# The reciprocal deviation of a layernorm as one power on GpSimd

**Profile.** The page is one execution under the profiler, slowest core; times in us unless marked ns, Lnnn a source line. Parts: engine busy times, 40 slices in busy tenths (PEclk is TensorE's granted clock), DMA queues, the critical chain, the costliest instruction groups (busy, mean ns, idle before and its releaser), DMA issues. The chain is left out here.

```text
span 1233.4 us, 18083 instructions
## 1 busy us (share of the span) xinstructions
PE 904.6 (73%) x4673; PEld 623.6 (51%) x4673; DVE 1052.3 (85%) x2831; ACT 877.6 (71%) x1976; POOL 768.3 (62%) x809
## 2 busy tenths in 40 slices
PE   1315654667658998899888985478988877999990
PEld 1213343344435665666656662236656644677770
DVE  4599899999998889999999999999999999444430
ACT  0468778888878778887888887889999977321210
POOL 5878888888437756888788751187777100047775
PEclk9956677676768999999999996679999989999995
DMA  4465465454443223443334322455666313467730
GB/s 138 65 120 129 110 165 147 134 175 140 124 165 112 86 78 121 145 165 107 111 113 144 133 82 105 142 174 178 202 197 226 129 60 114 162 231 233 244 125 31
DMA packets 72489, 171.52 MB, mean 139 GB/s; under 512 B 19635, under 2 KB 26315, under 8 KB 72418
## 3 DMA queue, kind: packets, MB, share of 16 engines
q1 hardware_dynamic: 53602, 151.21, 38.8%
q0 software_dynamic: 18816, 19.51, 6.4%
HBM read 105.95 MB, written 71.03 MB: 143 GB/s over the span
## 5 line engine op out<-in xcount | busy, mean ns | idle before, releaser
L928 ACT ACTIVATE work<-x_in,minus_mean_rstd,rstd 128x128 f32<-128x128 f32 x588 | 235.1, 481 | 114.7 <-DVE minus_mean_rstd L1204 114.6
L842 POOL DMA_INDIRECT x_in<-in_x,gather_index x196 | 234.4, 1196 | 60.2 <-issue 59.0
L1007 ACT ACTIVATE h<-x,minus_mean_rstd,rstd 128x128 f32<-128x128 f32 x588 | 234.6, 483 | 0.0
L955 ACT ACTIVATE work<-work,minus_mean_rstd,rstd 128x128 f32<-128x128 f32 x588 | 234.3, 481 | 0.0
L1127 PE MATMUL ps<-h1T,UW 128*128 128x512 f32 x224 | 124.8, 690 | 79.9 <-DVE h1T L1290 79.9
L275 DVE BATCH_NORM_STATS2 stats<-x_in 128x6 f32<-128x256 f32 x336 | 141.3, 424 | 22.4 <-DMA x_in<-in_x,gather_index 22.1
L1095 PE MATMUL ps<-ident,h 128*128 128x128 f32 x392 | 64.7, 315 | 109.9 <-ACT h L1007 109.6
L881 POOL DMA_INDIRECT map_value<-slot_of_node_scratch,map_index x98 | 123.7, 1262 | 28.8 <-issue 28.8
L275 DVE BATCH_NORM_STATS2 stats<-work 128x6 f32<-128x256 f32 x336 | 140.5, 419 | 0.0
L865 POOL DMA_INDIRECT slot_of_node_scratch<-map_value,map_index x98 | 122.2, 1247 | 27.8 <-issue 27.3
L1044 PE MATMUL ps<-uT,W 128*128 128x512 f32 x224 | 99.9, 569 | 36.6 <-ACT hidden L941 28.0
(11 more groups left out here) (110 smaller groups left out, 1848.5 us busy)
## 6 DMA issues: line engine op xcount, KB each, us to landing
x_in<-in_x SPq DMA_DIRECT2D x56, 448.0 KB, 4.1
out<-y SPq DMA_DIRECT2D x56, 448.0 KB
key_row<-in_keys SPq DMA_DIRECT2D x28, 448.0 KB, 5.8
e_in<-in_e SPq DMA_DIRECT2D x14, 448.0 KB, 4.8
v_scratch<-v SPq DMA_DIRECT2D x14, 448.0 KB, 5.5
edge_part_scratch<-hidden SPq DMA_DIRECT2D x14, 448.0 KB, 6.3
h_src_scratch<-h SPq DMA_DIRECT2D x14, 448.0 KB
v_window<-v_scratch SPq DMA_DIRECT2D x14, 448.0 KB, 5.0
```

Source lines behind the costliest of these rows:

```text
L842: pool.indirect_dma_start(out=X[(s + 3) % 4][:, u, :], out_offset=None, in_=x, in_offset=bass.IndirectOffsetOnAxis(ap=IX[n % 2][:, u:u + 1 ...
L928: ins = act.activation(W[s % 4][:, u, :], X[s % 4][:, u, :], ACT.Relu, bias=nb[:, 0, u:u + 1], scale=rs[:, 0, u:u + 1])
L955: ins = act.activation(W[(s - 2) % 4][:, u, :], W[(s - 2) % 4][:, u, :], ACT.Identity, bias=nb[:, 1, u:u + 1], scale=rs[:, 1, u:u + 1])
L1007: ins = act.activation(H1[q % 2][:, u, :], Z[q % 4][:, u, :], ACT.Relu, bias=nb[:, 2, u:u + 1], scale=rs[:, 2, u:u + 1])
```

**Timings so far.**

- median of 3 runs: 1236.09 us (1235.67 to 1238.7)
- the profiled execution: 1235.22 us, span 1233.4 us
- VectorE (DVE) busy: 1052.3 us, 85%
- TensorE (PE) busy: 904.6 us, 73%
- ScalarE (ACT) busy: 877.6 us, 71%
- GpSimd (POOL) busy: 768.3 us, 62%

**Computes.**

```python
edge_index = jnp.stack([src, dst])
h = jnp.maximum(_layernorm(x, axis=-1), 0.0)
x = x + _L0_gnn_ref(h, edge_attr_128, src, dst, ...)   # ends in a layernorm too
h = jnp.maximum(_layernorm(x, axis=-1), 0.0)
x = x + _L1_gnn_ref(h, edge_index, edge_attr_128, ...)

def _layernorm(x, axis=-1, eps=1e-05):
    m = jnp.mean(x, axis=axis, keepdims=True)
    v = jnp.var(x, axis=axis, keepdims=True)
    return (x - m) / jnp.sqrt(v + eps)

def _L0_gnn_ref(h, e_ij, src, dst, W1, b1, W2, b2, gamma, beta):
    neigh = jax.ops.segment_sum(h[src], dst, num_segments=N)
    u = neigh + jax.ops.segment_sum(e_ij, dst, num_segments=N)
    out = jax.nn.relu(u @ W1 + b1) @ W2 + b2 + h
    normed = (out - mean) * jax.lax.rsqrt(var + LN_EPS)
    return normed * gamma + beta

def _L1_gnn_ref(nodes, edge_index, edge_features, mw1, mb1, uw1, ub1, uw2, ub2):
    messages = silu(concat([nodes[src], edge_features]) @ mw1 + mb1)
    aggregated = segment_sum(messages, dst)
    updated = silu(concat([nodes, aggregated]) @ uw1 + ub1) @ uw2 + ub2
    return nodes + updated
```

**Change tried.** The first guess by integer arithmetic and the three rounds of correction go. VectorE makes variance + eps at the start of the tick, into one of two tiles of its own; GpSimd raises it to the power -0.5 as the first instruction of its tick, against a constant tile; VectorE makes the shift after the first of the four statistics of the work tile. In the kernel before, the shift stood after the third.

```diff
@@ gpsimd
             def step(t):
                 s = t.s
+                if 0 <= s - 1 < NQ + 4:
+                    pool.wait_ge(var_done, t.at(lambda q: q + 1, 1))
+                    pool.tensor_tensor(RS[(s - 1) % 2][:], VAR[(s - 1) % 2][:], MHALF[:], ALU.pow).then_inc(rstd_done, 1)
                 if is_kind(s + 3, SRC, DST):
@@ vector
-                if k == 0:
-                    ins = dve.tensor_scalar(var, st[:, :, 0:G, 2], 1.0 / D, EPS, ALU.mult, ALU.add)
-                elif k == 1:
-                    ins = dve.tensor_scalar(r.bitcast(I32), var.bitcast(I32), -0.5, MAGIC, ALU.mult, ALU.add)
-                elif k < 11:
...
-                    if k % 3 == 2:
-                        ins = dve.tensor_tensor(a, r, r, ALU.mult)
-                    elif k % 3 == 0:
-                        ins = dve.scalar_tensor_tensor(out=b, in0=var, scalar=-0.5, in1=a, op0=ALU.mult, op1=ALU.mult)
-                    else:
-                        ins = dve.scalar_tensor_tensor(out=rs[:] if k == 10 else r, in0=b, scalar=1.5, in1=r,
-                                                       op0=ALU.add, op1=ALU.mult)
+                dve.tensor_scalar(VAR[(s - 1) % 2][:], ST[(s - 1) % 2][:, :, 0:G, 2], 1.0 / D, EPS, ALU.mult, ALU.add).then_inc(var_done, 1)
+
+            def minus_mean_rstd(t):
...
+                dve.wait_ge(rstd_done, t.at(lambda q: q + 1, 1))
+                dve.scalar_tensor_tensor(out=NB[(s - 1) % 2][:], in0=ST[(s - 1) % 2][:, :, 0:G, 1], scalar=-1.0,
+                                         in1=RS[(s - 1) % 2][:], op0=ALU.mult, op1=ALU.mult).then_inc(chain_done, 1)
...
                 for j in range(PAIRS):
                     if exists(s - 2):
                         stats = pair_stats(dve, ST[s % 2], 1, W[(s - 2) % 4], j)
-                    if j < 3:
-                        chain(t, 9 + j)
+                    if j == 0:
+                        minus_mean_rstd(t)
```

More of the change, by code:

```diff
@@ L42 @@
 FAR = 1 << 17
-MAGIC = 1597463007.0
-CHAIN = 12
 PAIRS = (G + 1) // 2
@@ L211, in gnn_program @@
         NB = [sb(f"minus_mean_rstd_{i}", [P, 3, G]) for i in range(2)]
-        CS = sb("chain", [P, 8, 3, G])
+        VAR = [sb(f"variance_{i}", [P, 3, G]) for i in range(2)]
         W1 = sb("W1", [P, HID])
@@ L217, in gnn_program @@
         B1 = sb("B1", [P, HC])
+        MHALF = sb("minus_half", [P, 3, G])
         RB = sb("relu_b1", [P, HC, P])
@@ L319, in gnn_program @@
         st_done = sem("st_done")
+        var_done = sem("variance_done")
+        rstd_done = sem("rstd_done")
         chain_done = sem("chain_done")
@@ L817, in _ @@
                 pool.memset(ST[t][:], 1.0)
+            pool.memset(MHALF[:], -0.5)
             pool.memset(FARI[:], FAR)
@@ L920, in step @@
                 if 0 <= s < NQ + 4:
-                    act.wait_ge(chain_done, t.at(lambda q: CHAIN * (q + 1)))
+                    act.wait_ge(chain_done, t.at(lambda q: q + 1))
                     rs, nb = RS[s % 2], NB[s % 2]
@@ L1171, in _, with variance @@
             setup_vector(dve)
-            def chain(t, k):
+            def variance(t):
                 s = t.s
@@ L1190, in chain @@
-                if k == 0:
-                    ins = dve.tensor_scalar(var, st[:, :, 0:G, 2], 1.0 / D, EPS, ALU.mult, ALU.add)
-                elif k == 1:
-                    ins = dve.tensor_scalar(r.bitcast(I32), var.bitcast(I32), -0.5, MAGIC, ALU.mult, ALU.add)
-                elif k < 11:
-                    if k % 3 == 2:
-                        ins = dve.tensor_tensor(a, r, r, ALU.mult)
-                    elif k % 3 == 0:
-                        ins = dve.scalar_tensor_tensor(out=b, in0=var, scalar=-0.5, in1=a, op0=ALU.mult, op1=ALU.mult)
-                    else:
-                        ins = dve.scalar_tensor_tensor(out=rs[:] if k == 10 else r, in0=b, scalar=1.5, in1=r,
-                                                       op0=ALU.add, op1=ALU.mult)
-                else:
-                    ins = dve.scalar_tensor_tensor(out=nb[:], in0=st[:, :, 0:G, 1], scalar=-1.0, in1=rs[:], op0=ALU.mult, op1=ALU.mult)
@@ L1205, in chain @@
-                ins.then_inc(chain_done, 1)
+                if s >= 2:
+                    dve.wait_ge(chain_done, t.at(lambda q: q, 1))
+                dve.wait_ge(st_done, t.at(lambda q: q + 1, 1))
+                if s >= 3:
+                    last = 7 if exists(s - 7) else 5 if exists(s - 5) else 3
+                    dve.wait_ge({7: h1_done, 5: n_done, 3: h_done}[last], t.at(lambda q: q + 1, last))
+                dve.tensor_scalar(VAR[(s - 1) % 2][:], ST[(s - 1) % 2][:, :, 0:G, 2], 1.0 / D, EPS, ALU.mult, ALU.add).then_inc(var_done, 1)
@@ L1207, in step @@
+            def minus_mean_rstd(t):
+                s = t.s
+                if not 0 <= s - 1 < NQ + 4:
+                    return
+                dve.wait_ge(rstd_done, t.at(lambda q: q + 1, 1))
+                dve.scalar_tensor_tensor(out=NB[(s - 1) % 2][:], in0=ST[(s - 1) % 2][:, :, 0:G, 1], scalar=-1.0,
+                                         in1=RS[(s - 1) % 2][:], op0=ALU.mult, op1=ALU.mult).then_inc(chain_done, 1)
             def step(t):
@@ L1209, in step @@
                 stats = None
-                chain(t, 0)
-                chain(t, 1)
-                chain(t, 2)
+                variance(t)
                 if exists(s):
@@ L1218, in step @@
                         stats = pair_stats(dve, ST[s % 2], 0, X[s % 4], j)
-                    chain(t, 3 + j)
                 if exists(s - 2):
@@ L1234, in step @@
                         dve.tensor_tensor(w[:], w[:], each(CR), ALU.add).then_inc(g_done, 1)
-                chain(t, 7)
                 if exists(s - 1):
@@ L1241, in step @@
                     dve.tensor_tensor(W[s % 4][:], W[s % 4][:], each(GM), ALU.mult).then_inc(mul_done, 1)
-                chain(t, 8)
                 if exists(s - 2):
```

**Forecast.** VectorE was taken to bound the ticks, but the power joins GpSimd, which lies behind: destination +77 us, source +64 us, other ticks -32 us make +109 us, 1345 us; less 20 us for transfers, 1325 us, range 1270 to 1370 us.

**Effect.** New time over old: 1.3084, so slower.

The changed kernel takes 1616.65 us (median of 4 runs, 1613.89 to 1623.72) where the kernel before takes 1235.88 us in the same session: ratio 1.3084, 95% interval 1.3035 to 1.3134. The forecast was 1325 us, with 1370 us as its upper end; the direction was right, the size was not.

The account below looks back on a forecast made before the run.

Parts of the forecast that it names:

- VectorE's saving: In each VectorE tick, ten small instructions fewer would save about 1.0 us; 88 ticks would give 85 us.
- two powers with their hand-over, estimated at 0.8 us each: Source stage, GpSimd: on top of a full 22 us pair, with the relu's 3 us; +4.6 us, 14 pairs, +64 us.
- the forecast 26.6 us for a pair of source ticks: Source stage: GpSimd already fills the 22 us pair; relu and two powers add 4.6 us, 14 pairs, +64 us.
- 17 us for the destination step: Destination stage, between two shifts: relu, gathers, sum and power take about 17 us in place of 10.5, 6.5 us more.
- The loop: Destination stage: next power waits for shift, relu, gathers and sum; +5.5 us per pair, 14 pairs, +77 us.
- the destination pair's other tick: Destination stage: the tick outside the 17 us step saves 1 us, leaving +5.5 us per pair.
- the other 32 ticks keep the gain, -32 us: Ticks outside the 14 source and 14 destination pairs: VectorE's saving of about 1.0 us each stays, -32 us.
- 20 us taken off because long transfers would shrink: Indirect transfers: the long ones may shrink when spread out, so 20 us came off the 1345 us sum.

**Why the prediction was right in direction and far too low in size.**

The prediction said that the kernel would take 1325 us, from 1236 us, within 1270 to 1370 us. It took 1616.65 us.

**The main cause of the result.** A power of 128 x 21 numbers on GpSimd takes 3.74 us, and each of the 88 ticks has one between VectorE's variance and VectorE's shift. With a product in its place, which takes 0.24 us, and nothing else changed, the kernel took 1381.98 us: 234.7 of the 380.8 us are the power's own length. It acts both ways: with a power that GpSimd makes and nobody waits for, and a one-instruction stand-in for it on VectorE, the kernel took 1410.71 us, 182.5 us more than with the stand-in alone (1228.22 us) and 205.9 us less than the changed kernel. So the power costs both as time of GpSimd and as a wait of VectorE. The second cause is its place in GpSimd's order: with the stand-in on VectorE, and nothing of this step on GpSimd, the kernel took 1228.22 us, so a short instruction behind seven transfers costs 153.8 us. Moved to after the third transfer, the product gave 1278.73 us. VectorE's saving (nine small instructions there, ten in the change) is the small rest: 1228.22 us against 1235.88 us in the session of the change. These are three steps of one way from kernel to kernel, so 234.7 + 153.8 - 7.7 = 380.8 us holds by construction and checks nothing; it says how large each step is when taken in this order.

**The step that failed: the price of the power.** The prediction put "two powers with their hand-over, estimated at 0.8 us each". It named no row for this, and the kernel before has no such operation; GpSimd's small copies there take 0.2 to 0.6 us. A power over 7 columns took 1.53 us and over 21 columns 3.74 us, so it costs about 158 ns for each column and 0.42 us besides. A product of the same tiles took 0.24 us. With some 3 us more for each power, the forecast 26.6 us for a pair of source ticks would have been about 33 us, and 17 us for the destination step about 20 us: 33.8 and 20.3 us were measured. The Trainium skill, GPSIMD Engine Reference, section 2.1 "Instruction dispatch", says that a TENSOR_TENSOR, the kind of instruction used here, runs on GpSimd as an ordinary loop in software; a time that grows with the columns agrees with that. Its section 4.1 "Engine selection" has GpSimd about 2 times slower than VectorE for an elementwise add, mul or max with two inputs. The 128 x 21 product here took 0.24 us on GpSimd against 0.175 us for one on VectorE, 1.4 times, less than the page's factor. Carried over to the power, that factor would give 0.35 us as an estimate; the power took 15 times as long as the product, so the ratio for one operation says nothing of another.

**The loop was right, but the power was left out of the destination pair's other tick.** The prediction said that the next power can't start before this tick's shift, ScalarE's relu, GpSimd's gathers and its sum are done, 17 us in place of 10.5 us in the destination stage. The trace after has this very chain, in 20.3 us, 3.73 us of them the power; with a product in place of the power the same step took 16.2 to 18.7 us. For the pair's other tick it forecast 1 us less than the 15.2 us before. The tick took 16.0 us, and 12.5 us with the product: it holds a power as well, behind seven transfers of its own. So the pair rose from 25.7 to 35.8 us, 10.1 us in place of 5.5 us. In the source stage the prediction had 26.6 us for a pair of ticks that took 22 us; the product gives 26.8 us, the power 33.8 us.

**A second miss: "the other 32 ticks keep the gain, -32 us".** In the 14 message ticks GpSimd starts seven transfers per tick as well. In the kernel before it was busy 108.6 of the 150 us from 822 to 972 us, and some 95 pauses of 0.3 us between transfers fill another 28 us: little room for 3.74 us in a tick of 11.5 us. So, from the 67th to the 80th shift 150.2 us became 207.4 us, and with the product alone 175.4 us. The dense ticks before them lost too (99.8 to 130.3 us from the 58th to the 67th shift), since in every second one GpSimd's sum waits 10.3 to 12.6 us for the end of ScalarE's tick, and the power stood behind the sum.

**A third miss: 20 us taken off because long transfers would shrink.** They did not in sum: the indirect transfers of the five groups ahead of the last stage were busy 596.1 us before and 628.4 us after (234.4 + 122.2 + 123.7 + 67.0 + 48.8, and 249.9 + 108.3 + 131.7 + 79.2 + 59.3).

**VectorE's saving was sized rightly and worth nearly nothing.** The prediction counted 1.0 us per tick; with the one-instruction stand-in on VectorE a dense tick went from 10.4 to 9.3 us. Yet this kernel was only 0.9% faster, not 7%. VectorE then stood 74.1 us waiting for gathered x, against 22.1 us before. GpSimd, busy only 62% of the span in the kernel before, binds the source ticks and the message ticks of that kernel: in the latter it was busy 122.7 us and some 25 us between transfers, of 150.1 us, TensorE waited 12.6 us for the messages that it gathered, and VectorE 14.4 us for TensorE.

**What to carry to other kernels.**

Price an operation on another engine by a row of that very operation on that engine, and if there is none, give its length a wide range: one power on GpSimd replaced ten instructions on VectorE and was longer than all of them together (3.74 us against about 1.1 us, by the dense ticks). When a value crosses to an in-order engine and back, write down the whole loop and what stands ahead of the instruction there; moving it past four transfers was worth over 100 us, with either operation. And a bottleneck by busy share over the whole span can be a follower in the stages where another engine never pauses.

**What had not been expected of the hardware.**

- GpSimd's power: 1.53 us for 128 x 7 and 3.74 us for 128 x 21 numbers, against 0.24 us for a product of 128 x 21.
- The power's length costs nearly the same per microsecond over the whole range, 70 and 66 us of kernel time, as if it counted in 80% and 75% of the 88 ticks.
- Seven indirect transfers take GpSimd 8.6 to 9.2 us when none of them is long, and one of a batch is often much longer (1.0 us and up to 4.9 us in the same batch). With VectorE faster, the scatters' total rose from 122.2 to 141.5 us; with the power inside the batch a transfer of the destination stage took 0.26 us more than with a power that nobody waits for. What makes one long was not tried, and stays open.
- With the product inside the batch, GpSimd's one-element instruction that takes the waits in ahead of the transfers was recorded with 3.0 to 4.1 us in place of 0.18 us in 12 of 84 cases. Its mean over the run was 680 ns against 208 ns in the changed kernel. It isn't the product's doing alone: with nothing of this step on GpSimd, 5 of 84 took 3.0 to 3.1 us. Its cause is open too.
